# Graph attention on one core: the gathered sums weighted feature by feature, and two copies on another engine

### Which function is being tuned?

```python
def _gat(h, src, dst, W, a_src, a_dst, bias):          # H = 4 heads of D = 32 features
    g = (h @ W).reshape(N, H, D)
    es = jnp.einsum('nhd,hd->nh', g, a_src)
    ed = jnp.einsum('nhd,hd->nh', g, a_dst)
    e = jax.nn.leaky_relu(es[src] + ed[dst], 0.2)
    emax = jax.ops.segment_max(e, dst, num_segments=N)
    ex = jnp.exp(e - emax[dst])
    den = jax.ops.segment_sum(ex, dst, num_segments=N)
    alpha = ex / (den[dst] + 1e-16)
    out = jax.ops.segment_sum(alpha[:, :, None] * g[src], dst, num_segments=N)
    return out.reshape(N, H * D) + bias
...
src_sl, dst_sl = jnp.concatenate([src, loop]), jnp.concatenate([dst, loop])    # a loop at every node
h = jax.nn.gelu(x @ _spectral_norm(W_in) + b_in)
h = _layer_norm(jax.nn.gelu(_gat(h, src_sl, dst_sl, W1, att1_src, att1_dst, bias1)), g1, be1)
h = _layer_norm(jax.nn.gelu(_gat(h, src_sl, dst_sl, W2, att2_src, att2_dst, bias2)), g2, be2)
```

### Which lines change?

Both layers run the same function. `near_part` becomes feature-major like `state`, and four operations, one for each head, replace six that each weighted two places; all of them stand ahead of the six of `own_part`, behind the waits for all three transposed groups. TensorE takes a column of `near_part` with a stride of 12 elements as its weights. The copy of the carried sums into `msg` and, in layer 1, the copy of the destination scores `ed` go from VectorE to ScalarE.

```diff
--- before.py
+++ after.py
@@ -1096,6 +1096,7 @@
         arg_ready = ph.sem("arg_ready")
         wts_done = ph.sem("wts_done")
         keep_done = ph.sem("keep_done")
+        carried = ph.sem("carried")
         rows_used = ph.sem("rows_used")
         sums_ready = ph.sem("sums_ready")
         mixed = ph.sems("mixed")
@@ -1130,7 +1131,7 @@
         keep = ph.sb("keep", [128, C, W + 1])
         msg = ph.sb("msg", [128, C, W + 1])
         state = ph.sbs("state", [128, PW, W + 1], n=2)
-        near_part = ph.sb("near_part", [128, W, C])
+        near_part = ph.sb("near_part", [128, C, W])
         own_part = ph.sb("own_part", [128, W, C])
         y = ph.sb("y", [128, W * 128])
         sq = ph.sb("sq", [128, W * 128])
@@ -1149,7 +1150,8 @@
             pr = ph.ps("pr")
             pb = ph.pss("pb")
         block = ph.block()
-        K = (layer == 1) + 12 + 3 + W // 2 - 1 + 4 + SL * 3
+        STARTS = 3 + layer
+        K = (layer == 1) + 12 + 2 + W // 2 - 1 + 4 + H + SL
 
         def flat(x):
             return x.rearrange("p h a -> p (h a)")
@@ -1227,11 +1229,14 @@
 
         @block.scalar
         def _(act):
-            def weigh(i):
+            def weigh(i, b):
                 act.wait_ge(arg_ready, i + 1)
                 nc.scalar.activation(wts[:, :, :, :], arg[:, :, :, :], ACT.Exp).then_inc(wts_done, 1)
                 if later(i):
                     act.wait_ge(sums_ready, i * CUTS)
+                else:
+                    act.wait_ge(start, STARTS)
+                nc.scalar.activation(msg[:, :, 0], state[1 - b][:, 0:C, W], ACT.Copy).then_inc(carried, 1)
                 nc.scalar.activation(keep[:, :, :].rearrange("p (h d) a -> p h d a", h=H),
                                      arg[:, 0, :, :].unsqueeze(2).broadcast_to([128, H, D, W + 1]), ACT.Exp).then_inc(keep_done, 1)
 
@@ -1266,6 +1271,10 @@
                         last = nc.scalar.activation(g[b][:, a, :], pg[a // 3][:, a % 3 * GW:a % 3 * GW + GW], ACT.Copy,
                                                     scale=rstd[b][:, a:a + 1])
                     last.then_inc(g_ready, 1)
+                    act.wait_ge(g_ready, i + 1)
+                    j = i * W
+                    o = r["ed"][:, j:j + W, :] if isinstance(j, int) else r["ed"][:, bass.ds(j, W), :]
+                    nc.scalar.activation(o, g[b][:, :, C + H:GW], ACT.Copy).then_inc(ed_ready, 1)
                 else:
                     act.wait_ge(rt_done, i + 1)
                     if later(i):
@@ -1273,7 +1282,7 @@
                     nc.scalar.activation(rt[:, :], pr[0:W, 0:128], ACT.Copy).then_inc(rt_ready, 1)
 
             def body(i, b):
-                weigh(i)
+                weigh(i, b)
                 if later(i):
                     rows_on(i - 1, 1 - b)
                 if later(i, 2):
@@ -1294,7 +1303,7 @@
                     for a in range(A):
                         k = s * A + a
                         o = pt[s][:, a * 128:(a + 1) * 128]
-                        nc.tensor.matmul(o, near_part[:, k, :], r["ident"][:, :], start=True, stop=False)
+                        nc.tensor.matmul(o, near_part[:, :, k], r["ident"][:, :], start=True, stop=False)
                         last = nc.tensor.matmul(o, own_part[:, k, :], r["ident"][:, :], start=False, stop=True)
                     last.then_inc(turned[s], 1)
                 for s in range(SL):
@@ -1348,10 +1357,8 @@
             v_.memset(state[1][:, C + H:PW, :], -BIG).then_inc(start, 1)
             v_.memset(arg[:, :, :, 0:1], -BIG).then_inc(start, 1)
             v_.memset(fresh[:, :, 0:1], -BIG).then_inc(start, 1)
-            STARTS = 4
             if layer == 2:
                 v_.tensor_copy(sel[:, :, :], r["ident"][0:W, 0:W].unsqueeze(2).broadcast_to([W, W, 128])).then_inc(start, 1)
-                STARTS = 5
             dve.wait_ge(start, STARTS)
 
             def tops(v):
@@ -1412,17 +1419,8 @@
                         st.wait()
                         ins.then_inc(y0_ready, 1)
 
-            def kept_ed(i, b):
-                if layer == 2:
-                    return
-                dve.wait_ge(g_ready, i + 1)
-                j = i * W
-                o = r["ed"][:, j:j + W, :] if isinstance(j, int) else r["ed"][:, bass.ds(j, W), :]
-                v_.tensor_copy(o, g[b][:, :, C + H:GW]).then_inc(ed_ready, 1)
-
             def sums(st, i, b):
                 o, was = state[b], state[1 - b]
-                st.done(v_.tensor_copy(msg[:, :, 0], was[:, 0:C, W]))
                 dve.wait_ge(wts_done, i + 1)
                 w = wts[:, 1, :, :]
                 st.link(v_.tensor_copy(w[:, :, 0], dens(was)[:, :, W]))
@@ -1442,6 +1440,7 @@
                 st.link(v_.tensor_tensor(nw[:, :, :, :], wts[:, 2:4, :, 1:W + 1], rec[:, :, :].unsqueeze(1).broadcast_to([128, 2, H, W]),
                                          ALU.mult))
                 dve.wait_ge(rows_used, i + 1)
+                dve.wait_ge(carried, i + 1)
                 dve.wait_ge(keep_done, i + 1)
                 for c in range(0, C, CUT):
                     cut = slice(c, c + CUT)
@@ -1453,10 +1452,12 @@
                 for s in range(SL):
                     if later(i):
                         dve.wait_ge(turned[s], i)
+                for h in range(H):
+                    head = slice(h * D, h * D + D)
+                    st.done(v_.tensor_tensor(near_part[:, head, :], state[b][:, head, 1:W + 1],
+                                             nw[:, 0, h, :].unsqueeze(1).broadcast_to([128, D, W]), ALU.mult))
+                for s in range(SL):
                     for a in range(s * A, s * A + A, 2):
-                        near = state[b][:, 0:C, 1 + a:3 + a].rearrange("p (h d) a -> p a h d", h=H)
-                        st.done(v_.tensor_tensor(near_part[:, a:a + 2, :].rearrange("p a (h d) -> p a h d", h=H), near,
-                                                 over(nw[:, 0, :, a:a + 2].rearrange("p h a -> p a h"), D), ALU.mult))
                         ins = v_.tensor_tensor(own_part[:, a:a + 2, :].rearrange("p a (h d) -> p a h d", h=H),
                                                own[b][:, a:a + 2, 0:C].rearrange("p a (h d) -> p a h d", h=H),
                                                over(nw[:, 1, :, a:a + 2].rearrange("p h a -> p a h"), D), ALU.mult)
@@ -1475,7 +1476,6 @@
                     variance(i - 2)
                 if later(i, 3):
                     scaled(i - 3, 1 - b)
-                    kept_ed(i - 3, 1 - b)
                 sums(st, i, b)
                 mix(st, i, b)
                 assert st.n == K, st.n
@@ -1484,9 +1484,7 @@
             for i in (IT - 2, IT - 1):
                 variance(i)
                 scaled(i - 1, (i - 1) % 2)
-                kept_ed(i - 1, (i - 1) % 2)
             scaled(IT - 1, 0)
-            kept_ed(IT - 1, 0)
             Steps(dve, start, base=STARTS).link(v_.tensor_copy(r["tail"][:, 0:PW], state[0][:, :, W]))
```

### What did one profiled run look like?

One profiled execution on the slowest core, in us unless ns is written; L12 is line 12 of the kernel. 1 busy time (PEld: TensorE's weight loads), 2 busy tenths in 40 slices (PEclk: granted clock), 3 DMA queues, 4 the chain that ended last, 5 costly groups with the idle time before them and its releaser, 6 DMA issues. The chain is left out here.

```text
span 7150.2 us, 85389 instructions
## 1 busy us (share of the span) xinstructions
PE 4140.3 (58%) x18399; PEld 2834.7 (40%) x18399; DVE 5057.9 (71%) x13980; ACT 3674.8 (51%) x7763; POOL 4441.9 (62%) x4034
## 2 busy tenths in 40 slices
PE   2365268867997889888898840000005554655554
PEld 1143157766886334344343320000004544555332
DVE  5776278868996888888888855545547885887332
ACT  0255145644553666666666644434436665665222
POOL 0177578847884554555555557767767665764677
PEclk9677678877776999999999975555557776777767
DMA  0277865535553000001000026656657884554444
GB/s 8 74 215 211 111 159 179 183 114 155 176 179 121 29 24 30 29 25 34 24 28 31 24 75 194 195 165 203 201 185 259 277 275 157 188 186 140 155 151 132
DMA packets 592074, 947.30 MB, mean 132 GB/s; under 512 B 182168, under 2 KB 386720, under 8 KB 591952
## 3 DMA queue, kind: packets, MB, share of 16 engines
q1 hardware_dynamic: 482144, 700.59, 31.5%
q0 software_dynamic: 109808, 245.44, 12.1%
HBM read 488.06 MB, written 457.66 MB: 132 GB/s over the span
## 5 line engine op out<-in xcount | busy, mean ns | idle before, releaser
L2040 ACT ACTIVATE od_t<-od_z,r_tanh_bias 128x512 f32<-128x512 f32 x1200 | 849.7, 720 | 584.5 <-DVE od_z L1931 551.3
L1983 PE MATMUL od_pz<-od_t,r_WbWa 128*128 128x512 f32 x2400 | 1085.4, 593 | 1.5 <-ACT od_z L2030 1.5
L1910 POOL TENSOR_TENSOR od_tt<-od_t 128x512 f32<-128x512 f32 x400 | 528.8, 1322 | 633.4 <-ACT od_t L2040 633.3
L1983 PEld LDWEIGHTS od_pz<-od_t,r_WbWa 128*128 128x128 f32 x2400 | 455.2, 190 | 579.4 <-issue 534.6
L2209 PE MATMUL hf_pc<-r_tail,r_carry 128*128 128x129 f32 x4 | 1.5, 488 | 1118.8 <-PEq L94 1118.8
L2163 DVE SCALAR_TENSOR_TENSOR h_sums<-h_sums,r_same,h_rows 128x129 f32<-128x129 f32 x792 | 280.8, 355 | 497.1 <-issue 217.5
L1931 DVE SCALAR_TENSOR_TENSOR od_z<-od_pz,od_zs 128x512 f32<-128x512 f32 x900 | 603.8, 682 | 37.4 <-PE od_pz L1983 37.4
L1906 POOL TENSOR_TENSOR od_ut<-od_u,od_t 128x512 f32<-128x512 f32 x300 | 461.6, 1546 | 255.1 <-ACT od_t L2040 246.8
L1082 POOL DMA_INDIRECT ga_rows<-w_g,r_src x396 | 410.2, 1036 | 179.4 <-issue 117.0
L1082 POOL DMA_INDIRECT ga_rows<-w_g,r_src_at x396 | 420.5, 1062 | 124.3 <-issue 116.6
L1082 POOL DMA_INDIRECT hn_rows<-w_p,r_src_at x396 | 394.9, 997 | 158.4 <-issue 112.5
(11 more groups left out here) (637 smaller groups left out, 12661.6 us busy)
## 6 DMA issues: line engine op xcount, KB each, us to landing
w_state<-ga_state SPq DMA_DIRECT2D x66, 884.0 KB, 3.7
w_agg<-h_agg SPq DMA_DIRECT2D x66, 780.0 KB, 7.4
w_p<-h_mean SPq DMA_DIRECT2D x66, 774.0 KB
w_g<-ni_row SPq DMA_DIRECT2D x396, 68.5 KB
w_g<-ga_g SPq DMA_DIRECT2D x33, 816.0 KB
ga_own<-w_te SPq DMA_DIRECT2D x33, 792.0 KB
ga_own<-w_g SPq DMA_DIRECT2D x33, 792.0 KB
h_own<-w_agg SPq DMA_DIRECT2D x33, 780.0 KB
```

The source lines that it names most:

```text
L1910: nc.gpsimd.tensor_tensor(out=tt[s][:, :], in0=tk[1][s][:, :], in1=tk[2][s][:, :], op=ALU.add).then_inc(tt_ready[s], 1)
L1983: nc.tensor.matmul(pz[s][:, :], r[w][:, :], src[s][:, :], start=True, stop=True).then_inc(mm_done[s], 1)
L2040: nc.scalar.activation(tk[k][s][:, :], (zs if k == 0 else z)[s][:, :], ACT.Tanh, bias=r["tanh_bias"][:, b:b + 1]).then_inc(t_ready[s], 1)
```

### What were the times without the change?

| what | value |
|---|---|
| median of 3 runs | 7145.38 us |
| the profiled execution | 7151.88 us, span 7150.2 us |
| mean granted TensorE clock | 0.773 |
| busy share of the span: TensorE, VectorE, ScalarE, GpSimd | 58%, 71%, 51%, 62% |
| VectorE busy, 1160 to 1260 us (layer 1) | 85.64 of 100 us |
| TensorE, VectorE, GpSimd busy, 1880 to 1980 us (layer 2) | 96.53, 92.86, 81.39 of 100 us |

### Faster or slower?

New time over old: 1.016, so slower.

The changed kernel took 7256.97 us (median of 4 runs, 7240.76 to 7265.60), against 7142.76 us for the kernel before in the same comparison. The ratio is 1.016, with a 95% interval from 1.0146 to 1.0173: the change costs about 114 us. The profiled execution took 7254.24 us, with a span of 7252.3 us.

What follows compares the result with a forecast made beforehand. It took GpSimd as full in layer 1 and TensorE as nearly without a pause in layer 2. Gains of 10 us, about 10 us and a tail of a few, together about 27 us, gave 7118 us, range 7070 to 7190.

Steps and rivals of the forecast that it cites:

- the sum: Both attention layers: VectorE saves some 1.5 us a round, 100 us over 66 rounds, of which about 27 us show.
- 10, 10 and "a few": Gain of 10 us in layer 1; in layer 2 about 10 us of slack towards TensorE's waits, and a tail of a few.
- the way to the other side: Layer 2: TensorE's 48-byte stride slows its weight loads, 80 us or half that, about 7185 us; chance of slower 0.30.
- a lower clock: TensorE in layer 2: a lower clock might hide some of the stride's 80 us over 33 rounds, leaving half.
- VectorE's four operations a round: near_part on VectorE: four operations of 384 elements at about 0.6 us each, 2.4 us a round instead of 3.5.
- the two copies would not show on ScalarE: Copies fall into ScalarE's spare time, except layer 1's score copy ahead of the table load, some tenths of a microsecond a round.

### Why was the prediction wrong?

**The main cause.** TensorE takes each column of near_part, the weighted sums, as weights. The new layout makes it read them with a stride of 12 elements (48 bytes) where they lay side by side before, and each of these loads takes 359 ns in the mean instead of 225 ns, over 24 loads a round and 66 rounds. As loads overlap, a load costs less than it lasts: from start to start 0.255 us instead of 0.11 in rounds of layer 1 at the full clock. With this stride alone put into it, the kernel before took 7282.71 us instead of 7150.2; with everything of the change but this stride it took 7136.71 us. The Trainium skill's page "SBUF — State Buffer", section "Door 1: The DMA port swizzle (why `[64,N]` ≈ `[32,N]`)", says that accesses that each land in another 16-byte line of the memory pay a penalty, and that a stride is free up to 4 elements of fp32. This stride is 12 elements, and the trace agrees that it costs time: 359 ns against 225. As one stride alone was run, that the 16-byte lines are the reason is not shown.

**The step that failed: the sum put TensorE's strided loads at nothing.** It left TensorE's matmuls as they were and counted only what VectorE saves, 27 us (10, 10 and "a few", which needs a few to be 7). Measured, the near matmuls, those that take near_part, rose from 355.6 to 558.2 us over both layers, and the kernel took 7256.97 us instead of the 7118 forecast. The strided loads stood in the prediction as the way to the other side, at 7185 us, and a slowdown had a chance of 0.30; that case was the true one, and its price was too low, as it counted half of layer 2 and nothing of layer 1. The warning was in the trace of before and the prediction used it for that price: VectorE reads the same sums at 587 ns with a stride and its other operand at 411 ns without.

**Layer 2: the full price was right, in part by luck.** There TensorE, and not VectorE, was the busiest engine before (96.53 against 92.86 of 100 us), so what is added to its work adds to the time. The prediction put 0.1 us on each of 24 near matmuls a round, 80 us in all, and took half of it off for a lower clock. Measured in layer 2, a near matmul went from 176.0/696 = 0.253 us to 240.7/672 = 0.358 us, which is 0.105 us more, and layer 2 took about 86 us more. Nothing was to be taken off: the 0.253 us had been measured at this layer's mean granted clock of 0.77 already. That 0.1 us came out is in part luck, as it was scaled by a ratio of VectorE (587/411 = 1.43); the same stride gave a ratio of 1.77 in layer 1.

**Layer 1: left out of the price.** That case counted nothing for layer 1, where GpSimd set the pace. From 960 to 1520 us, first before, then after the change:

```profile
L1314 PE MATMUL ga_pg<-r_W2c,ga_y 128*128 128x136 f32 x705 | 153.8, 408 | 92.7 <-ACT ga_g L1266 92.7
L1297 PE MATMUL ga_pt<-r_ident,ga_near_part 128*128 128x128 f32 x696 | 135.9, 277 | 0.0
```

```profile
L1306 PE MATMUL ga_pt<-r_ident,ga_near_part 128*128 128x128 f32 x654 | 226.4, 428 | 0.0
L1323 PE MATMUL ga_pg<-r_W2c,ga_y 128*128 128x136 f32 x672 | 132.1, 380 | 39.6 <-ACT ga_g L1271 39.6
```

A near matmul went from 135.9/696 = 0.195 us to 226.4/654 = 0.346 us, or 3.6 us a round over 24 of them, and TensorE had only 92.7 us of waiting for the buffer of layer 2's projection in 30 rounds, 3.1 us a round. It used up part of that room (39.6 us in 28 rounds are left) and then set the pace itself, together with ScalarE. The trace after shows the loop in one round of layer 1; first TensorE's rows of the timeline without the transposes, then ScalarE's:

```profile
1212.66 4.72 PE L1323 MATMUL ga_pg<-r_W2c,ga_y 128*128 128x136 f32 x24 [1.29 <-ACT ga_g L1271]
1226.13 2.74 PE L1311 MATMUL ga_pt<-ga_y,r_cen 128*128 128x512 f32 x6
...
1232.73 3.05 PE L1323 MATMUL ga_pg<-r_W2c,ga_y 128*128 128x136 f32 x24 [1.29 <-ACT ga_g L1271]
```

```profile
1226.33 0.60 ACT L1251 ACTIVATE ga_y<-ga_pt 128x512 f32<-128x512 f32 x1 [2.42 <-PE ga_pt L1307]
...
1228.91 0.60 ACT L1261 ACTIVATE ga_sq<-ga_pt 128x512 f32<-128x512 f32 x1 [0.26 <-PE ga_pt L1311]
1229.40 3.27 ACT L1271 ACTIVATE ga_g<-ga_pg,ga_rstd 128x136 f32<-128x136 f32 x12
```

The projection (L1323) begins when ScalarE has emptied its buffer (`ga_g`). ScalarE does that only behind the squares (`ga_sq`), the squares follow the last gelu (`ga_y`), the last gelu follows the last transpose, and the transposes follow the projection: 20.1 us a turn (1212.66 to 1232.73). In the kernel before, `ga_g` waited 51.5 us for GpSimd's roots from 960 to 1520 us; now it waits 4.7 us for them. GpSimd fell back to waiting, 47.3 us. Layer 1 took 35.8 us more.

**What held.** The estimate for VectorE's four operations a round, about 0.6 us each, was near: 554 ns. That the two copies would not show on ScalarE was right: moved alone, they gave a ratio of 0.9999 to the kernel before. Near_part's own saving is less clear. With everything but TensorE's stride the kernel gained 13.5 of the 27 us forecast, but with operations of 825 ns; in the one profiled execution layer 1 took 628.7 us instead of 639.2 and layer 2 713.7 instead of 713.9. What the 554 ns operations would give beside contiguous loads was not measured.

### What carries over to other kernels?

A layout that suits the engine that writes a tile must be priced on the engine that reads it, in its own instructions: here VectorE saved 102.7 us (232.6 - 129.9) on near_part, work that ran beside other full engines, and TensorE paid 202.6 us (558.2 - 355.6) of matmul time, of which 122 us show in the two layers. Before one works on a busy engine, see whether the others in the loop have any idle time: in layer 1 GpSimd and in layer 2 TensorE were full too, and the rest of the change, with contiguous loads for TensorE, gained 13.5 us. A new wait on the engine that was relieved can be a sign and not the cause. With a second buffer of near_part, VectorE's wait ahead of it went, other waits grew, and the kernel took 7266.52 us, no less than with it (7256.97).

### What was not expected of the hardware?

The strided load takes about the same time at both levels of TensorE's clock. In a round of layer 1 at a granted clock of 0.99 to 1.00 (2.4 GHz), two loads of near_part and then two of own_part took 0.51 and 0.25 us from start to start, instead of 0.22 and 0.22 before. In rounds of layer 2 there are stretches at 0.50 (1.2 GHz); first after the change, then before:

```profile
2014.31 0.63 PEld L1306 LDWEIGHTS ga_pt<-r_ident,ga_near_part 128*128 128x128 f32 x2
2014.83 0.53 PEld L1307 LDWEIGHTS ga_pt<-r_ident,ga_own_part 128*128 128x128 f32 x2
2015.24 0.63 PEld L1306 LDWEIGHTS ga_pt<-r_ident,ga_near_part 128*128 128x128 f32 x2
```

```profile
2004.28 0.55 PEld L1297 LDWEIGHTS ga_pt<-r_ident,ga_near_part 128*128 128x128 f32 x2
2004.70 0.55 PEld L1298 LDWEIGHTS ga_pt<-r_ident,ga_own_part 128*128 128x128 f32 x2
2005.13 0.55 PEld L1297 LDWEIGHTS ga_pt<-r_ident,ga_near_part 128*128 128x128 f32 x2
```

The strided pair took 0.52 us, the contiguous ones 0.41 to 0.43. So the stride added 0.29 us to a pair at the higher level and 0.10 us at the lower. Per near matmul the rise was 0.151 us in layer 1, at a mean granted clock of 0.84 before (960 to 1520 us), and 0.105 us in layer 2, at 0.77 before (1680 to 2220 us). VectorE paid for strides in the same case too: 256 elements read with a stride of 52 bytes took 587 ns, against 411 ns for 256 without one; 384 written with a stride of 512 bytes took 825 ns, against 554 ns for 384 read and written in rows of twelve.
